# Moving scalings, residuals and copies between VectorE, GpSimd and ScalarE in a four-stage kernel

### What does this kernel compute?

```python
x = _layernorm(x + _L0_gnn_ref(x, adj, Wqkv, Wo))       # causal attention with adj as bias
x = _layernorm(x + _L1_gnn_ref(x, adj, W, a))           # graph attention
x = _layernorm(x + _L2_gnn_ref(x, adj, ...))            # two graph convolutions, four LSTMs of 1 to 4 steps
x = _layernorm(x + _L3_gnn_ref(x, adj, adj, ...))       # graph transformer
# inside _L3_gnn_ref
lam_max = jnp.linalg.eigvalsh(L)[-1] + 1e-08            # the kernel gets it by 26 squarings of a matrix
h = relu(_layernorm(L_norm @ x @ Wc + bc, g1, be1)); x1 = h + x
o = softmax(mask(q @ k.T / sqrt(hd))) @ v @ Wo + bo     # 4 heads
x2 = _layernorm(x1 + o, g2, be2)
m = gelu(x2 @ W1 + b1) @ W2 + b2
return _layernorm(x2 + m, g3, be3)
```

### Which lines change?

The computation is the same. Orders of all lists are written anew, and some words change their engine. A word that can now be on one of three engines waits, where its predecessor stood on another engine, for that predecessor. In the MLP and at the end of the transformer the words that move are:

| word | from | to |
|---|---|---|
| `m_gain3:2`, `:4`, `:6` | VectorE | GpSimd |
| `m_res4:1`, `:2` | VectorE | GpSimd |
| `t_x2:0` | VectorE | GpSimd |
| `m_skip:0`, `:6`, `:7` | GpSimd | VectorE |
| `m_copy:3`, `:4`, `t_copy_inv:3`, `t_copy_v:3`, `t_copy_k:0`, `t_copy_q:2` | VectorE | ScalarE |
| `m_norm3:1`, `t_copy_x1T:3`, `t_copy_pT:12` | ScalarE | VectorE |

In the stages before them `copy_values:1`, `copy_xT:5`, `copy_m1:1` to `:3`, `relu_1:2`, `relu_2:1` and `:2`, `high_W`, some `split_high` and some `keep_square` also change between ScalarE and VectorE.

```diff
+def engine_of(word):
+    return [word in order.split() for order in (TENSOR, SCALAR, VECTOR, GPSIMD)].index(True)
+
 def after_switch(eng, sem, name, n):
-    if n > 0 and on_vector(f"{name}:{n}") != on_vector(f"{name}:{n - 1}"):
+    if n > 0 and engine_of(f"{name}:{n}") != engine_of(f"{name}:{n - 1}"):
         eng.wait_ge(sem, n)
...
 def mlp_gpsimd(nc, pool, t, s):
...
+    def gain_3(i):
+        b = i % RING
+        after_switch(pool, s["gained"], "m_gain3", i)
+        pool.wait_ge(s["norms"][0]["normed"], i + 1)
+        nc.gpsimd.tensor_tensor(M["part"][:, b], M["part"][:, b], over(t["rep"][:, 4, :], PART), ALU.mult).then_inc(s["gained"], 1)
+
+    def residual_4(i):
+        b = i % RING
+        after_switch(pool, s["res4_ready"], "m_res4", i)
+        pool.wait_ge(s["gained"], i + 1)
+        pool.wait_ge(s["skip_ready"], i + 1)
+        after(pool, s["normed_a"], i - RING + 1)
+        nc.gpsimd.tensor_tensor(M["res4"][:, b], M["part"][:, b], half(M["skip"], i), ALU.add).then_inc(s["res4_ready"], 1)
...
 def mlp_vector(nc, dve, t, s):
...
+    def skip(i):
+        after_switch(dve, s["skip_ready"], "m_skip", i)
+        dve.wait_ge(tr_norm["normed"], i * PART // GROUP + 1)
+        nc.vector.tensor_tensor(half(M["skip"], i), half(t["X"], i), over(t["rep"][:, 5, :], PART), ALU.add) \
+            .then_inc(s["skip_ready"], 1)
...
 GPSIMD = """
...
-    t_rstd0:1 t_rstd1:0 t_rstd1:1 t_rstd0:2 t_spread_inv:0 m_skip:0 m_skip:1 m_skip:2 t_rstd1:2 t_rstd0:3 t_rstd2:0
-    t_rstd1:3 t_spread_inv:1 t_spread_inv:2 m_skip:3 m_skip:4 m_skip:5 t_rstd2:1 m_skip:6 t_spread_inv:3 m_skip:7
-    t_rstd2:2 t_rstd2:3 m_rstd3:0 m_rstd3:1 m_rstd3:2 m_rstd3:3 m_rstd4:0 m_rstd3:4 m_rstd3:5 m_rstd4:1 m_rstd4:2
-    m_rstd3:6 m_rstd3:7 m_rstd4:3 m_rstd4:4 m_rstd4:5 m_rstd4:6 m_rstd4:7
+    t_rstd1:0 t_rstd0:1 t_rstd0:2 t_rstd1:1 t_rstd0:3 t_spread_inv:0 t_rstd1:2 m_skip:1 m_skip:2 m_skip:3 t_rstd2:0
+    t_rstd1:3 t_spread_inv:1 t_x2:0 m_skip:4 m_skip:5 t_rstd2:1 t_spread_inv:2 t_spread_inv:3 t_rstd2:2 t_rstd2:3
+    m_rstd3:0 m_rstd3:1 m_rstd3:2 m_gain3:2 m_res4:1 m_res4:2 m_rstd3:3 m_rstd3:4 m_rstd3:5 m_rstd4:0 m_rstd4:1
+    m_rstd4:2 m_gain3:4 m_rstd3:6 m_rstd3:7 m_rstd4:3 m_gain3:6 m_rstd4:4 m_rstd4:5 m_rstd4:6 m_rstd4:7
```

More of the change, by code:

```diff
@@ L92 @@
 TENSOR = """
[L93 to L102, removed]
@@ L103 @@
-    squaring:24 token_products:1 squaring:25 rayleigh_product:0 token_products:3 token_products:8 rayleigh_sums:0
+    first_fill:0 fuse:0 keys:0 fuse:1 values:0 keys:1 scores:0 sum_squares:0 keys:2 scores:1 values:1 scores:2
+    squaring:0 turn_probs:0 fuse_layer_1:0 squaring:1 values:2 mix:0 turn_probs:1 sum_diagonal:2 keys:3 squaring:2
+    mix:1 squaring:3 turn_probs:2 squaring:4 values:3 sum_diagonal:5 scores:3 turn_x:4 squaring:5 mix:2 squaring:6
+    scores:4 squaring:7 turn_probs:3 values:4 turn_x:5 sum_diagonal:8 mix:3 squaring:8 scores:5 turn_probs:4
@@ new lines @@
+    squaring:9 turn_x:6 values:5 squaring:10 mix:4 scores:6 turn_probs:5 sum_diagonal:11 turn_x:7 squaring:11 mix:5
+    squaring:12 scores:7 squaring:13 values:6 sum_diagonal:14 turn_probs:6 squaring:14 values:7 mix:6 squaring:15
+    turn_probs:7 spread_1:0 squaring:16 spread_1:1 project_1:0 sum_diagonal:17 mix:7 spread_2:0 squaring:17
+    project_1:1 project_2:0 spread_2:1 spread_1:2 project_2:1 token_products:0 squaring:18 project_1:2 spread_1:3
+    squaring:19 token_products:2 sum_diagonal:20 project_1:3 squaring:20 spread_2:2 spread_2:3 squaring:21 project_2:2
@@ L104 @@
+    squaring:22 token_products:4 sum_diagonal:23 project_2:3 squaring:23 token_products:6 squaring:24 state_products:6
+    token_products:1 squaring:25 rayleigh_product:0 token_products:3 token_products:8 rayleigh_sums:0
     token_products:10 state_products:10 token_products:5 token_products:12 state_products:12 token_products:7
@@ L113 @@
[L113 to L117, removed]
@@ L118 @@
-    m_up:4 m_turn:6 m_up:5 m_down:4 m_down:5 m_turn:7 m_up:6 m_up:7 m_down:6 m_down:7
+    token_products:21 state_products:21 t_turn_x1:0 t_mask:3 t_mask:0 t_mask:1 t_keys:0 t_queries:0 t_turn_h:2
+    t_mask:2 t_scores:0 t_spread:1 t_project:1 t_values:0 t_fill:4 t_fill:5 t_turn_x1:1 t_turn_h:3 t_mask:4 t_mask:6
+    t_queries:1 t_spread:2 t_keys:1 t_project:2 t_values:1 t_turn_probs:0 t_mask:5 t_turn_probs:1 t_turn_probs:2
+    t_turn_probs:3 t_mask:7 t_scores:1 t_turn_inv:0 t_turn_x1:2 t_mix:0 t_keys:2 t_queries:2 t_out:0 t_spread:3
@@ new lines @@
+    t_fill:8 t_project:3 t_mask:9 t_values:2 t_turn_probs:4 t_turn_probs:5 t_mask:8 t_turn_probs:6 t_turn_probs:7
+    t_mask:10 t_mask:11 t_scores:2 t_turn_inv:1 t_mix:1 t_turn_x1:3 t_out:1 t_keys:3 t_queries:3 t_values:3 t_mask:14
+    t_mask:13 t_turn_probs:8 t_turn_probs:9 t_mask:15 t_turn_probs:10 t_mask:12 t_turn_probs:11 t_scores:3
+    t_turn_inv:2 m_turn:0 t_mix:2 m_turn:1 t_out:2 t_turn_probs:12 t_turn_probs:13 m_fill:0 m_up:0 t_turn_probs:14
+    t_turn_probs:15 m_turn:2 t_turn_inv:3 t_mix:3 m_up:1 m_turn:3 t_out:3 m_down:0 m_up:2 m_up:3 m_turn:4 m_down:1
@@ L119 @@
+    m_down:2 m_down:3 m_turn:5 m_up:4 m_up:5 m_down:4 m_turn:6 m_down:5 m_turn:7 m_up:6 m_up:7 m_down:6 m_down:7
 """
 SCALAR = """
[L121 to L139, removed]
@@ L140 @@
-    m_norm1a:5
+    copy_keys:0 copy_keys:1 copy_keys:2 exps:0 copy_values:1 copy_probT:0 exps:1 copy_values:2 copy_probT:1 exps:2
+    keep_square:3 copy_keys:3 keep_square:4 copy_probT:2 normalise_a:0 copy_values:3 copy_xT:4 keep_square:6 exps:3
+    normalise_a:1 keep_square:7 slopes:4 copy_probT:3 exps:4 normalise_a:2 copy_values:4 slopes:5 copy_probT:4
+    copy_xT:6 copy_values:5 exps:5 normalise_a:3 copy_probT:5 slopes:6 copy_xT:7 exps:6 normalise_a:4 keep_square:13
+    slopes:7 copy_values:6 exps:7 normalise_a:5 keep_square:15 copy_probT:7 copy_values:7 copy_m1:0 relu_1:0 copy_m2:0
@@ new lines @@
+    relu_1:1 normalise_a:6 relu_2:0 copy_m2:1 normalise_a:7 gates:0 keep_square:18 tanh_cell:0 gates:2 relu_1:3
+    tanh_cell:2 copy_m2:2 keep_square:22 gates:4 tanh_cell:4 relu_2:3 gates:6 gates:1 tanh_cell:6 tanh_cell:1
+    split_high:10 gates:8 tanh_cell:8 gates:3 tanh_cell:3 gates:10 tanh_cell:10 gates:5 tanh_cell:5 gates:12
+    tanh_cell:12 gates:7 gates:14 tanh_cell:7 tanh_cell:14 split_high:18 split_high:11 gates:9 tanh_cell:9 gates:16
+    tanh_cell:16 gates:11 tanh_cell:11 gates:18 tanh_cell:18 gates:13 tanh_cell:13 gates:20 tanh_cell:20 gates:15
@@ new lines @@
+    tanh_cell:15 gates:17 t_copy_m1:0 tanh_cell:17 gates:19 tanh_cell:19 gates:21 t_copy_x1T:0 tanh_cell:21 t_copy_k:0
+    t_copy_q:0 t_copy_m1:1 t_exps:0 t_copy_v:0 t_exps:1 t_exps:2 t_copy_x1T:1 t_exps:3 t_copy_m1:2 t_copy_v:1
+    t_copy_pT:0 t_copy_pT:1 t_copy_pT:2 t_copy_pT:3 t_copy_x1T:2 t_exps:4 t_exps:5 t_copy_k:2 t_copy_q:2 t_copy_m1:3
+    t_exps:6 t_exps:7 t_copy_v:2 t_copy_pT:4 t_copy_pT:5 t_copy_pT:6 t_copy_pT:7 t_norm2:0 t_copy_inv:1 t_exps:8
+    t_exps:9 t_exps:10 t_exps:11 t_copy_v:3 t_copy_pT:8 t_copy_pT:9 t_copy_pT:10 t_copy_pT:11 t_copy_inv:2 t_exps:12
@@ L141 @@
+    t_exps:13 t_exps:14 t_exps:15 t_copy_pT:13 t_copy_pT:14 t_copy_pT:15 t_copy_inv:3 m_gelu:0 m_gelu:1 m_gelu:2
+    m_copy:3 m_gelu:3 m_gelu:4 m_gelu:5 m_copy:4 m_gelu:6 m_gelu:7 t_norm2:3 m_norm3:0 m_copy:5 m_gelu:8 m_gelu:9
+    m_norm3:2 m_gelu:10 m_gelu:11 m_copy:6 m_copy:7 m_gelu:12 m_gelu:13 m_norm3:3 m_gelu:14 m_gelu:15 m_norm3:4
+    m_norm3:5 m_norm1a:0 m_norm1a:1 m_norm3:6 m_norm1a:2 m_norm3:7 m_norm1a:3 m_norm1a:4 m_norm1a:5
 """
 VECTOR = """
-    idle:0 copy_fused:0 copy_fused:1 copy_values:0 symmetric:0 biased:0 masks:0 row_max:0 norm_square:0 add_rows:0
@@ L144 @@
[L144 to L158, removed]
@@ L159 @@
-    fresh_kept:10 kept_part:10 hidden:10 fresh_part:5 laplacian:0 split_low:7 hidden:5 fresh_kept:12 kept_part:12
-    hidden:12 copy_first:14 split_low:16 fresh_kept:7 split_high:18 kept_part:7 fresh_part:14 hidden:14 hidden:7
-    copy_first:9 fresh_part:9 split_low:11 split_high:13 hidden:9 fresh_kept:16 kept_part:16 hidden:16 split_low:18
-    fresh_kept:11 split_low:13 kept_part:11 fresh_kept:18 kept_part:18 hidden:11 split_low:20 hidden:18 fresh_kept:13
-    kept_part:13 hidden:13 split_high:17 copy_first:15 fresh_kept:20 kept_part:20 split_low:17 hidden:20 fresh_part:15
@@ L164 @@
-    t_res0:0 hidden:15 t_stats0:0 t_moments0:0 split_low:19 t_norm0:0 t_res0:1 fresh_kept:17 kept_part:17 t_stats0:1
-    t_moments0:1 hidden:17 split_low:21 t_stats1:0 t_moments1:0 fresh_kept:19 kept_part:19 t_scale:0 hidden:19
-    t_shift:0 t_skip:0 fresh_kept:21 kept_part:21 t_norm0:1 hidden:21 t_copy_k:0 t_res0:2 t_stats0:2 t_max:0
-    t_moments0:2 t_max:1 t_max:2 t_stats1:1 t_moments1:1 t_scale:1 t_shift:1 t_skip:1 t_norm0:2 t_max:3 t_res0:3
-    t_stats0:3 t_copy_q:1 t_invert:0 t_moments0:3 t_copy_k:1 t_stats1:2 t_moments1:2 t_scale:2 t_shift:2 t_skip:2
@@ L169 @@
-    t_max:4 t_copy_inv:0 t_max:5 t_max:6 t_weigh:0 t_norm0:3 t_copy_q:2 t_max:7 t_res2:0 t_stats2:0 t_moments2:0
```

(80 more changed lines are left out.)

20 lines of the change are left out of this document (12 added, 8 removed).

### What did one profiled run look like?

How to read it: one execution, slowest core, us unless ns; L and a number is a source line. 1 busy time by engine, 2 the same in 40 slices (tenths; PEclk the granted TensorE clock), 3 DMA queues, 4 the chain that set the end, 5 groups by cost and what they waited for, 6 DMA issues and landing times.

```text
span 232.1 us, 4738 instructions; the slowest of 8 cores (231.1 to 232.1 us)
## 1 busy us (share of the span) xinstructions
PE 210.1 (91%) x1462; PEld 164.7 (71%) x1467; DVE 181.3 (78%) x640; ACT 164.0 (71%) x451; POOL 49.7 (21%) x81
## 2 busy tenths in 40 slices
...
GB/s 137 241 311 312 16 1 3 0 6 0 0 3 0 0 1 1 3 0 0 0 3 0 0 0 4 0 1 0 3 0 4 3 1 0 3 0 1 3 68 113
DMA packets 5321, 7.20 MB, mean 31 GB/s; under 512 B 1201, under 2 KB 3761, under 8 KB 5042
## 3 DMA queue, kind: packets, MB, share of 16 engines
...
...
## 4 chain that ended last, share of the span: by engine, by line
PE 67%; DVE 13%; ACT 10%; issue 4%; DMA 4%; POOL 1%; ACTq 0%; DVEq 0%; POOLq 0%
PE bank L1119 8%; PE bank L1072 4%; PE bank L1094 4%; ACT raw L1378 4%; PE bank L1074 4%; PE bank L1073 4%; ACT gate L1136 3%; PE bank L686 3%; PE bank L722 3%; PE bank L552 3%; DMA adjs<-in_adjs_dram 3%; PE bank L1332 2%; DVE mlp_st L304 2%; PE bank L1313 2%; PE bank L433 2%
## 5 line engine op out<-in xcount | busy, mean ns | idle before, releaser
L1136 ACT ACTIVATE gate<-bank,cols 128x256 f32<-128x256 f32 (+2 forms) x78 | 41.1, 563 | 14.0 <-PE bank L1119 11.7
L1578 POOL TENSOR_TENSOR tr_rstd<-tr_mv,half 128x4 f32<-128x4 f32 x12 | 12.4, 1042 | 111.4 <-DVE tr_mv L312 111.4
L1119 PE MATMUL bank<-state,raw 128*128 128x256 f32 (+2 forms) x96 | 28.3, 438 | 0.1
L1072 PE MATMUL bank<-token_high,W_high 128*128 128x256 f32 (+2 forms) x60 | 22.1, 369 | 0.9 <-ACT gate L1136 0.9
L1378 ACT ACTIVATE raw<-bank,tr_top 128x128 f32<-128x128 f32 x64 | 22.5, 398 | 0.2 <-DVE tr_top L1478 0.2
L1119 PEld LDWEIGHTS bank<-state,raw 128*128 128x128 f32 x96 | 17.6, 190 | 6.6 <-issue 2.9
L1074 PE MATMUL bank<-token_low,W_high 128*128 128x256 f32 (+2 forms) x60 | 19.7, 328 | 0.0
L1073 PE MATMUL bank<-token_high,W_low 128*128 128x256 f32 (+2 forms) x60 | 19.7, 328 | 0.0
L1150 ACT ACTIVATE gate<-cell 128x512 f32<-128x512 f32 (+2 forms) x22 | 11.2, 512 | 8.4 <-DVE cell L1182 4.8
L1378 ACT ACTIVATION_READ_ACCUMULATOR raw<-bank,tr_top 128x1 f32 x64 | 15.2, 238 | 0.0
L869 POOL TENSOR_TENSOR rstd<-mv,half 128x4 f32<-128x4 f32 x8 | 8.1, 1009 | 30.4 <-DVE mv L312 22.1
...
## 6 DMA issues: line engine op xcount, KB each, us to landing
...
bg<-bpart SPq DMA_DIRECT2D x9, 0.5 KB, 1.7
```

The source lines that it names most:

```text
L1072: nc.tensor.matmul(bank(t, k, b, g), t["W_high"][:, q, g, :], high, start=True, stop=False)
L1119: nc.tensor.matmul(bank(t, k, b, g), t["raw"][:, 1, q * GATES + g, :], view(L["state"], k, b), start=False, stop=True) \
L1136: nc.scalar.activation(view(L["gate"][g], k, b), bank(t, k, b, g), ACT.Tanh if g == G else ACT.Sigmoid, bias=t["cols"][:, q * GATES + g:q ...
L1578: nc.gpsimd.tensor_tensor(rs[:, :], mv[:, 0, :, 1], t["half"][:, :], ALU.pow).then_inc(s["norms"][n]["rstd_ready"], 1)
```

### What were the times without the change?

| | |
|---|---|
| median of 3 runs | 233.73 us (233.41 to 235.54) |
| profiled execution, its own time | 234.12 us |
| span of its slowest core (core 6) | 232.1 us (all cores 231.1 to 232.1) |
| granted TensorE clock, mean of the cores | 0.979 to 0.985 |
| busy: PE, DVE, ACT, POOL | 210.1, 181.3, 164.0, 49.7 us |
| PE in the chain that ended last | 67% of the span |
| DVE, ACT in that chain | 13%, 10% |

### What was predicted before the run?

Different engines bound different stretches: TensorE most, VectorE's chain of waits after 204 us. Gains of 1.4 us in the last stretch and 0.3 us earlier gave 233.7 - 1.7 = 232.0 us, range 229.6 to 234.4 us.

### Faster or slower?

Faster: a run takes 0.6% less time than it did.

The changed kernel takes 232.71 us (median), the kernel before on the same chips 233.79 us. The ratio is 0.994, with a 95% interval of 0.9921 to 0.996, so it is faster by about 1.4 us (0.4 to 0.8%). The ratio leaves out executions that one die spends in a slower state; the two medians alone lie 1.08 us apart (0.5%), which is inside the interval. The profiled execution has a span of 230.7 us on its slowest core, and 229.3 to 230.7 us on all.

What follows compares the result with a forecast made beforehand.

Steps and rivals of the forecast that it cites:

- VectorE bounds the MLP, and 2.9 us net taken from it is worth half, 1.4 us: Last stretch, after 204 us: waits run almost wholly on VectorE, which loses 2.9 us net; half, 1.4 us, counted as gained.
- A word on GpSimd costs about 0.73 us, 0.3 us more than on VectorE: MLP scalings: about 0.731 us each on GpSimd, 3.7 us for five; with the hop about 0.3 us longer than on VectorE.
- TensorE, full until 220 us, does not end sooner, and the chain behind its last product remains: End of kernel: lighter VectorE doesn't end TensorE sooner; residual, statistics, root and normalisation, twice, remain; limits gain to 1.4 us.
- The moves in the earlier stages are worth little: Stages where TensorE is full: the other moves bring little, perhaps 0.3 us in the gap of 140 to 160 us.
- The rival, that roots queue on GpSimd behind scalings and TensorE stalls at the start of the transformer: GpSimd scalings wait for ScalarE; both effects cost 1 us each, giving 235.7 us; chance 0.11 for slower by over 1%.

### Why the time fell by 1.4 us, and which step of the prediction missed

The prediction was 232.0 us (1.7 us faster, range 229.6 to 234.4), and the change measured 232.71 us against 233.79, a ratio of 0.994 (0.9921 to 0.996). That is about 1.4 us. That the two sums lie so near is in part luck: the MLP gave about what was forecast for it (1.29 us for 1.4), the transformer twice as much (0.60 us for 0.3), and a longer store at the end took 0.40 us back.

**The main cause** is the new order of the MLP together with five of its words (three scalings and two residuals) on GpSimd instead of VectorE. With only the MLP part of the change the kernel has a ratio of 0.9931 (0.9915 to 0.9946), and VectorE ends 8.20 us after TensorE's last product instead of 9.55. In the changed kernel about half of that fall is work that is no longer left there (7.84 us busy instead of 8.56), and half is a stand for ScalarE before VectorE's last normalisations (0.20 us instead of 0.97). Both halves of the change are needed. The three scalings and two residuals put on GpSimd in the old order make the kernel slower, at 1.0032 (1.002 to 1.0045), with 0.65 us more behind the last product. The new orders, with the few other words that move and these five back on VectorE, leave 0.19 us of the MLP's gain (24.22 us from the transformer's last product to the last work of VectorE, where it was 24.41 before and is 23.12 in the changed kernel), and the whole kernel has a ratio of 0.9966 (0.9938 to 0.9993) then: TensorE stands 0.75 us for ScalarE, which stood for VectorE. Order and the other moves of the MLP (two copies to ScalarE, one normalisation to VectorE) were not tried apart from each other, and in each of the two experiments one placing of the five words was tried.

**Point by point:**

- *VectorE bounds the MLP, and 2.9 us net taken from it is worth half, 1.4 us.* The size was right: the MLP's share is 24.41 - 23.12 = 1.29 us. The reason given was incomplete. The forecast let any relief of VectorE count by half of its amount, and no row gave that half, so the hit was luck. The five words alone cost 0.75 us, and with the new order of the MLP they are a gain. GpSimd executes its list in order, and its reciprocal roots are what VectorE and ScalarE wait for. A word of 0.73 us in front of a root delays the whole normalisation (in the kernel with the five words alone VectorE stood 0.72 us for one root), though VectorE saves only 0.41 us.
- *A word on GpSimd costs about 0.73 us, 0.3 us more than on VectorE.* It holds: 0.723 and 0.732 us against 0.41 us. VectorE's words that ran at the same time didn't slow down: two sums of the residual and its bank that fell wholly beside a moved word took 0.408 and 0.425 us, and the same two 0.407 and 0.424 us with the five words back on VectorE. By the Trainium skill, "GPSIMD Engine Reference", section 4.1 (Engine selection), elementwise work with two inputs is about twice as slow on GpSimd; the trace agrees, the ratio is 0.73/0.41 = 1.8. The same page of the Trainium skill, section 1 (Specifications), says that GpSimd shares its SBUF interfaces with VectorE, with contention where a VectorE instruction has two inputs in SBUF. No run here shows that case: VectorE's scalings and its residuals from `val` and `skip` are of that kind, and none of them ran while GpSimd was at a moved word (0 ns of overlap on all cores), and the sums named above have one input in a bank.
- *TensorE, full until 220 us, does not end sooner, and the chain behind its last product remains.* This step failed. TensorE ends 0.55 us sooner relative to the LSTM's end (71.83 us instead of 72.38), and what follows is 1.35 us shorter. The new order of the transformer, with the words moved in it, removes stops of TensorE for copies (0.34, 0.61 and 0.18 us before; one of 0.45 us is new). With the transformer part alone the ratio is 0.9978 (0.9964 to 0.9991). The forecast gave this stage 0.3 us, and expected it between 140 and 160 us, where TensorE is least busy; there the stops remain as they were (2.28 us in the first 18 us of the transformer in both kernels, among them 1.00 and 0.85 us for the first scores before, and 0.77 and 0.84 us after).
- *The moves in the earlier stages are worth little.* With these alone the ratio is 1.0009 (0.9991 to 1.0028).
- *The rival, that roots queue on GpSimd behind scalings and TensorE stalls at the start of the transformer.* The queue is real, and happened in the old order. In the changed kernel it doesn't hold VectorE up: its waits of over 0.1 us hold none for a root of the MLP, though the last root of all (226.28 to 226.98 us) still stands right before its last normalisation. The stall at the start of the transformer did not come, as the 2.28 us in both kernels show. The chain of waits has left VectorE for TensorE and ScalarE. GpSimd executes eleven words of the MLP back to back there (from 213.27 us), so it has little room left there.

**What stays open:** the parts add up to a little more than the whole. The ratios of the three parts multiply to 0.9918, the change measures 0.994 (0.9921 to 0.996). The product has an interval of its own, by my estimate from the three measured ones 0.989 to 0.9946, so the gap may be noise. In the profile the shares are -0.60 us (transformer), -1.29 us (MLP) and +0.40 us: the last store ends 2.79 us after VectorE's last row, against 2.38 before and 2.33 to 2.53 in the kernel with the MLP part alone. Five of the eight cores of that one profile show 2.77 to 3.25 us. Whether this comes from the eight cores storing closer together or is particular to that execution was not tested.
